# Stores of a two-layer convolution sequence: all 128 partitions in one transfer, queues taking turns by rows

## The chip, the cores and the metric

The kernel runs on 8 cores of one Trainium2 chip, each with its own two of the 16 images; the cores exchange nothing. The metric is the device time of the slowest core in microseconds. The profile shows one execution, on that core.

## What is computed

Layer 0 is a spectral convolution (a Hartley transform, a mix of the lowest 20 x 20 modes over the channels, the transform back), a Gaussian blur over all four axes and a mask that keeps the low half of the column frequencies' positions. Layer 1 is a residual block of two 3 x 3 convolutions with batch norm and PReLU. Cut to what matters:

```python
# x: (16, 64, 128, 128)
x_ht = dht_2d(x)
out_ht[:, :, :20, :20] = compl_mul2d(x_ht[:, :, :20, :20], w1)
x = gaussian_smoothing_4d(dht_2d(out_ht) / (H * W)) * mask
out = _prelu(_bn(_conv3x3(_bn(x, 0), w1), 1), a1)
out = _prelu(_bn(_conv3x3(out, w2), 2) + x, a2)
```

## The kernel before

Each core has B = 2 images of 64 channels and 128 x 128 pixels. The program is written out by hand, one list of instructions per engine, with semaphores between them; nothing reorders it. In the first part SyncE's queue loads the images and their neighbours in pieces of 640 KB through a ring of buffers, and TensorE transforms them; then come the mix of modes, with its weights over the same ring, and the way back. In the last part each image is convolved in G = 9 steps, each of which gives four pairs of output columns.

The result of a core is put together in `obuf`, 128 partitions by 2 images by 64 rows by 128 columns: partition 64t + c holds channel c, and of the image's 128 rows the half t (t = 0 the upper, 1 the lower), so one partition holds 64 rows of 128 floats of each image. ScalarE (line 604) and VectorE (line 913) write the computed columns there, step by step. The columns that the mask leaves constant, 36 to 93, GpSimd fills by copying one finished column (line 462), in FILL = 4 parts of 16 rows for each image; after each part it raises `mid_ready` (image 0) or `last_mid_ready` (image 1). Image 0's fills stand among GpSimd's work for the steps of image 1.

The stores go from `obuf` to DRAM by `store_rows` (lines 320 to 324), 16 rows of one half of the image each, 64 partitions of 8 KB, 512 KB in all. For image 0 SyncE's queue waits for a fill and then issues two stores, one for each half (lines 354 to 358). For image 1 it waits for all four fills and for ScalarE's columns (line 360 and 361) and issues the four stores of the upper half; ScalarE's own queue, behind its last column, waits for the fills and for both engines' columns and issues the four of the lower half (lines 677 to 681). SyncE ends with a wait for all stores (line 365). In the profile SPq and ACTq are the queues of SyncE and ScalarE, and `out_dram<-obuf` at L323 is a store.

Of the kernel before, what the change touches and what calls it, by code (L numbers as in the profile page):

```python
# [12 lines left out]
CORES, IMAGES, C, N, K = 8, 16, 64, 128, 20  # L13
B = IMAGES // CORES
# [61 lines left out]
G = 9  # L76
# [29 lines left out]
FILL = 4  # L106
# [17 lines left out]
def conv_seq_kernel(nc, x, wmix, wconv, pcol, prow, fwd, f2tab, cblur, ytab, lift, rowfun, ident, out):  # L124
    with ExitStack() as ctx:
        def sem(name):
            return ctx.enter_context(nc.semaphore(name))

        def sb(name, shape, dt=F32, stack=ctx):
            return stack.enter_context(nc.sbuf_tensor(name, shape, dt))  # L130
# [60 lines left out]
        obuf = sb("obuf", [128, B, C, N])  # L191
# [73 lines left out]
        cols_out = [sem(f"cols_out_{e}") for e in ("act", "dve")]  # L265
        mid_ready = sem("mid_ready")
        v_lo_repeated = sem("v_lo_repeated")
        stored = [sem(f"stored{s}") for s in range(B)]
# [48 lines left out]
                    dst = obuf[half * C:(half + 1) * C, b, :, w0 + par:w0 + par + 2 * ne - 1:2]  # L317
                    yield dst.rearrange("p h e -> p e h"), src, SIGN2[par * C:(par + 1) * C]

        def store_rows(engine, b, t, rows):  # L320

            dst = out[b][:, t * C + rows.start:t * C + rows.stop, :]
            engine.dma_start(dst.rearrange("c h w -> c (h w)"),  # L323
                             obuf[t * C:(t + 1) * C, b, rows].rearrange("p h w -> p (h w)")).then_inc(stored[b], 16)

        @block.sync
        def _(sp):
            def load(n):

                src = x[n] if n < NX else wmix[:, (n - NX) * XL:(n - NX + 1) * XL]  # L330
                for h, (i0, i1) in enumerate(LAST_PIECES if n == NX - 1 else X_PIECES):
                    part = slice(i0 * XW, i1 * XW)
                    if n >= XR and h < XS:

                        sp.wait_ge(x_lo_ready, XS * (n - XR) + h + 1 + (h > 0 and n - XR == NX - 1))
                    landed = x_last_in if h == XS else x_in[n % XR][h]
                    sp.dma_start(ring[:, n % XR, part], src[:, part]).then_inc(landed, 16)  # L337

            sp.dma_start(fwd_sb[:, :], fwd).then_inc(fwd_in, 16)
            sp.dma_start(ident_sb[:, :], ident).then_inc(ident_in, 16)  # L340
            for n in range(NX):
                load(n)
            for dst, src in ((pcol_sb[:, :], pcol), (prow_sb[:, :, :], prow)):
                sp.dma_start(dst, src).then_inc(norm_in, 16)
            sp.dma_start(f2_sb[:, :], f2tab).then_inc(f2_in, 16)
            for n in range(NX, NX + WCUT):
                load(n)
            for dst, src in ((w_f[:, :, :, :], wconv), (rowfun_sb[:, :, :], rowfun)):
                sp.dma_start(dst, src).then_inc(prep_in, 16)
            for dst, src in ((cblur_sb[:, :], cblur), (ytab_sb[:, :], ytab), (lift_sb[:, :], lift)):  # L350
                sp.dma_start(dst, src).then_inc(consts_in, 16)


            for part in range(FILL):
                sp.wait_ge(mid_ready, part + 1)
                rows = slice(part * C // FILL, (part + 1) * C // FILL)
                for t in range(2):
                    store_rows(sp, 0, t, rows)

            sp.wait_ge(last_mid_ready, FILL)  # L360
            sp.wait_ge(cols_out[0], G * B)
            for part in range(FILL):
                store_rows(sp, B - 1, 0, slice(part * C // FILL, (part + 1) * C // FILL))
            for b, count in enumerate((2 * FILL, 2 * FILL)):
                sp.wait_ge(stored[b], 16 * count)

        @block.gpsimd
# [108 lines left out]
        def _(act):  # L476
# [10 lines left out]
            for n in range(NX):  # L487
                if n >= 2:

                    act.wait_ge(x_used, n - 1)  # L490
                for part, _, landed in x_pieces(n):
                    act.wait_ge(*landed)
                    act.activation(x_hi[:, n % 2, part], ring[:, n % XR, part], ACT.Copy).then_inc(x_hi_ready, 1)  # L493
                if n > 0:
                    take_rows(n - 1)
# [14 lines left out]
            for k in range(KH // 2):  # L510

                act.wait_ge(mix_full, k + 1)
                for p in range(2):
                    rows = slice(p * C, (p + 1) * C)
# [162 lines left out]
            act.wait_ge(last_mid_ready, FILL)  # L677
            for written in cols_out:
                act.wait_ge(written, G * B)
            for part in range(FILL):  # L680
                store_rows(act, B - 1, 1, slice(part * C // FILL, (part + 1) * C // FILL))

        @block.vector
        def _(dve):
# [702 lines left out]
```

## Time and profile before

| | us |
|---|---|
| median of 3 runs | 339.15 |
| the profiled execution's own time | 339.44 |
| its span, slowest core (core 2) | 337.9 |
| spans of the other cores | 335.6 to 337.8 |
| TensorE busy in the span | 292.0 (86%) |
| VectorE, ScalarE, GpSimd busy | 243.2, 211.8, 112.9 |
| DMA share of the chain of waits | 27% |

The span runs from the first to the last instruction of the core; the own time has what lies around it too, 1.5 us. The busy shares are means over stages with different limits: the DMA share of the chain is the loads of the first half.

### The profile page before, as it was taken

The numbers are of one execution on the slowest core, as the hardware profiler recorded it, in microseconds if no ns is written. First come the engines' busy times: TensorE is split into PE (matmuls) and PEld (weight loads), VectorE is DVE, ScalarE is ACT, GpSimd is POOL, SyncE is SP. The second block draws the span as 40 slices with busy tenths as digits, with TensorE's granted clock in tenths as the row PEclk, the third lists the DMA queues.
The fourth block names the chain that finished last, engine by engine and source line by source line (L and its number), as shares of the span: only waits on it lengthen the run. The fifth ranks groups of instructions, "written<-read, shape, count | busy, mean of one in ns | idle before, by whom it ended". The sixth has DMA issues, their size and how long they took to land.

```text
span 337.9 us, 6931 instructions; the slowest of 8 cores (335.6 to 337.9 us)
## 1 busy us (share of the span) xinstructions
PE 292.0 (86%) x2328; PEld 279.6 (83%) x2328; DVE 243.2 (72%) x355; ACT 211.8 (63%) x316; POOL 112.9 (33%) x124
## 2 busy tenths in 40 slices
PE   0799889989999989999999999999999999959400
PEld 0799889989998989899998899999999998949300
DVE  0588778878888979656565358997787888979900
ACT  2666667667677767211025568899998998766500
POOL 8000000000000000032586048465564479998400
PEclk9999999999999999999999999999999999997955
DMA  7999999999999999996000000000000036740087
GB/s 172 328 339 331 331 336 339 327 327 338 335 326 342 336 327 316 334 327 226 10 2 2 1 0 2 2 0 4 2 0 0 3 63 170 172 98 2 1 239 258
DMA packets 13546, 59.70 MB, mean 177 GB/s; under 512 B 1740, under 2 KB 2504, under 8 KB 12488
## 3 DMA queue, kind: packets, MB, share of 16 engines
q1 hardware_dynamic: 13192, 57.16, 52.5%
q10 hardware_dynamic: 320, 2.10, 1.9%
q8 instruction: 20, 0.33, 0.4%
q14 instruction: 14, 0.11, 0.1%
HBM read 50.87 MB, written 8.39 MB: 175 GB/s over the span
## 4 chain that ended last, share of the span: by engine, by line
PE 42%; DMA 27%; DVE 8%; POOL 7%; issue 6%; ACT 4%; SPq 2%; DVEq 0%; POOLq 0%; ACTq 0%
DMA ring<-in_x_dram 27%; PE bank L1186 8%; PE bank L1054 7%; PE bank L1136 6%; PE bank L1017 5%; PE bank L1172 3%; PE bank L1102 3%; PE bank L1037 3%; DVE x_lo L747 3%; PE bank L1023 2%; PE bank L1211 2%; ACT x_hi L493 2%; POOL v_f L385 2%; SPq L337 2%; DVE obuf L913 2%
## 5 line engine op out<-in xcount | busy, mean ns | idle before, releaser
L747 DVE TENSOR_TENSOR x_lo<-ring,x_hi 128x1280 fp32r<-128x1280 f32 (+1 forms) x65 | 95.0, 1468 | 19.8 <-ACT x_hi L493 18.8
L493 ACT ACTIVATE x_hi<-ring 128x1280 fp32r<-128x1280 f32 (+1 forms) x65 | 81.8, 1259 | 41.1 <-DMA ring<-in_x_dram 40.6
L1017 PE MATMUL bank<-x_hi,fwd_split 128*80 128x256 f32 x640 | 86.1, 285 | 16.5 <-ACT x_hi L493 16.1
L1017 PEld LDWEIGHTS bank<-x_hi,fwd_split 128*80 128x80 f32 x640 | 77.2, 151 | 21.1 <-issue 20.7
L299 POOL TENSOR_TENSOR xx<-hbuf 64x40 f32<-64x40 f32 (+1 forms) x8 | 2.7, 338 | 141.7 <-ACT hbuf L504 138.8
L1186 PE MATMUL bank<-v_hi,w_hi 128*128 128x256 f32 x144 | 43.0, 299 | 6.2 <-DVE v_lo L859 2.9
L604 ACT ACTIVATE obuf<-y,coef 64x256 f32<-64x256 f32 (+2 forms) x56 | 39.1, 698 | 8.9 <-DVE y L887 7.4
L1023 PE MATMUL bank<-x_lo,fwd_split 128*80 128x256 f32 x320 | 44.2, 284 | 0.0
L1186 PE MATMUL bank<-v_hi,w_lo 128*128 128x256 f32 x144 | 40.8, 284 | 0.0
L1186 PE MATMUL bank<-v_lo,w_hi 128*128 128x256 f32 x144 | 40.8, 284 | 0.0
L1023 PEld LDWEIGHTS bank<-x_lo,fwd_split 128*80 128x80 f32 x320 | 37.3, 148 | 0.0
L1186 PEld LDWEIGHTS bank<-v_hi,w_hi 128*128 128x128 f32 x144 | 27.8, 193 | 7.6 <-issue 7.3
L383 POOL TENSOR_TENSOR v_f<-act_f 128x512 f32<-128x512 f32 x18 | 22.3, 1240 | 21.6 <-DVE act_f L844 21.6
L393 POOL TENSOR_TENSOR pq<-m 128x256 f32<-128x256 f32 x18 | 20.4, 1132 | 26.1 <-ACT m L628 23.9
L1186 PEld LDWEIGHTS bank<-v_lo,w_hi 128*128 128x128 f32 x144 | 27.9, 193 | 0.3
L1186 PEld LDWEIGHTS bank<-v_hi,w_lo 128*128 128x128 f32 x144 | 27.7, 192 | 0.0
L859 DVE TENSOR_TENSOR v_lo<-v_f,v_hi 128x1024 fp32r<-128x1024 f32 x18 | 25.4, 1413 | 1.4 <-ACT v_hi L617 0.9
L844 DVE SCALAR_TENSOR_TENSOR act_f<-neg,coef,bank 128x512 f32<-128x512 f32 x18 | 13.4, 744 | 13.8 <-ACT neg L598 13.8
L1054 PE MATMUL bank<-xx,ring 128*128 128x112 f32 x200 | 22.5, 275 | 0.0
L1054 PEld LDWEIGHTS bank<-xx,ring 128*128 128x128 f32 x200 | 22.4, 192 | 0.0
L737 DVE COPY tbuf<-bank 128x160 f32<-128x160 f32 x32 | 14.4, 450 | 8.8 <-PE bank L997 8.8
L617 ACT ACTIVATE v_hi<-v_f 128x1024 fp32r<-128x1024 f32 x18 | 19.0, 1056 | 2.2 <-PE bank L1211 1.6
(133 smaller groups left out, 506.2 us busy)
## 6 DMA issues: line engine op xcount, KB each, us to landing
ring<-in_x_dram SPq DMA_DIRECT2D x63, 640.0 KB, 16.8
ring<-in_wmix_dram SPq DMA_DIRECT2D x10, 640.0 KB, 19.9
out_dram<-obuf SPq DMA_DIRECT2D x12, 512.0 KB, 5.8
out_dram<-obuf ACTq DMA_DIRECT2D x4, 512.0 KB, 11.0
w_f<-in_wconv_dram SPq DMA_DIRECT2D x1, 768.0 KB
f_sb<-in_f2tab_dram SPq DMA_DIRECT2D x1, 487.0 KB, 19.0
ring<-in_x_dram SPq DMA_DIRECT2D x1, 384.0 KB, 16.5
prow_sb<-in_prow_dram SPq DMA_DIRECT2D x1, 320.0 KB, 17.5
```

The costliest lines, as they stand in the source:

```text
L383: pool.tensor_tensor(v[:, :, 0:4:3, :], a[:, :, 0:N].rearrange("p e (h s) -> p e s h", s=2), a[:, :, 2:2 + N].rearrange("p e (h s) -> p e ...
L393: pool.tensor_tensor(pq[:, :, 0], m12[:, :, 0], m12[:, :, 1], ALU.add)
L493: act.activation(x_hi[:, n % 2, part], ring[:, n % XR, part], ACT.Copy).then_inc(x_hi_ready, 1)
L604: last = act.activation(dst, src, ACT.Copy, scale=sign)
L617: last = act.activation(v_hi[:, at:at + 4], v_f[:, (G * b + j) % AR], ACT.Copy)
L747: dve.tensor_tensor(x_lo[:, n % 2, part], ring[:, n % XR, part], x_hi[:, n % 2, part].bitcast(F32), ALU.subtract).then_inc(x_lo_ready, 1)
L859: last = dve.tensor_tensor(v_lo[:, at:at + 4], v_f[:, n % AR], v_hi[:, at:at + 4].bitcast(F32), ALU.subtract)
L1017: pe.matmul(full, fwd_split[:, t, i * NF:i * NF + BF], x_hi[:, n % 2, i * XW:(i + 1) * XW], start=i + t == 0, stop=False)
L1023: last = pe.matmul(full, fwd_split[:, 0, i * NF:i * NF + BF], x_lo[:, n % 2, i * XW:(i + 1) * XW], start=False, stop=i == BI - 1)
L1054: last = pe.matmul(flat[:, at:at + MIX_WIDE], ring[:, n % XR, m * 128:(m + 1) * 128], xx[cut][:, x_at:x_at + MIX_WIDE], start=True, stop=True)
L1136: last = pe.matmul(bank[:, z_bank(b, n), 0:12 * NP], w[:, 2 * kh + t, :], v[:, 12 * k + t:12 * k + t + 12, :], start=m == 0, stop=m == len ...
L1186: last = pe.matmul(halves[m], w[:, 2 * m + t, :], v[:, at:at + 4, m, :], start=t == 0 and k == 0 and m == ms[0], stop=t == 1 and k == 2 an ...
```

## The change

A store covers both halves of the image at once: 16 rows of each half, all 128 partitions of `obuf`, 1 MB. On the DRAM side the address is therefore written as half, channel, then 16 rows of 128 floats. For image 0 SyncE's queue issues one store after each fill in place of two. For image 1 SyncE's queue takes parts 0 and 2 and ScalarE's takes parts 1 and 3; SyncE's now waits for both engines' columns. The final wait counts four stores per image.

```diff
--- before.py
+++ after.py
@@ -317,11 +317,12 @@
                     dst = obuf[half * C:(half + 1) * C, b, :, w0 + par:w0 + par + 2 * ne - 1:2]
                     yield dst.rearrange("p h e -> p e h"), src, SIGN2[par * C:(par + 1) * C]
 
-        def store_rows(engine, b, t, rows):
-            dst = out[b][:, t * C + rows.start:t * C + rows.stop, :]
-            engine.dma_start(dst.rearrange("c h w -> c (h w)"),
-                             obuf[t * C:(t + 1) * C, b, rows].rearrange("p h w -> p (h w)")).then_inc(stored[b], 16)
+        def store_rows(engine, b, rows):
+            dst = out[b].rearrange("c (t h) w -> t c h w", t=2)[:, :, rows, :]
+            engine.dma_start(dst.rearrange("t c h w -> t c (h w)"),
+                             obuf[:, b, rows].rearrange("p h w -> p (h w)")).then_inc(stored[b], 16)
 
         @block.sync
         def _(sp):
@@ -354,14 +355,14 @@
             for part in range(FILL):
                 sp.wait_ge(mid_ready, part + 1)
                 rows = slice(part * C // FILL, (part + 1) * C // FILL)
-                for t in range(2):
-                    store_rows(sp, 0, t, rows)
+                store_rows(sp, 0, rows)
 
             sp.wait_ge(last_mid_ready, FILL)
-            sp.wait_ge(cols_out[0], G * B)
-            for part in range(FILL):
-                store_rows(sp, B - 1, 0, slice(part * C // FILL, (part + 1) * C // FILL))
-            for b, count in enumerate((2 * FILL, 2 * FILL)):
+            for written in cols_out:
+                sp.wait_ge(written, G * B)
+            for part in range(0, FILL, 2):
+                store_rows(sp, B - 1, slice(part * C // FILL, (part + 1) * C // FILL))
+            for b, count in enumerate((FILL, FILL)):
                 sp.wait_ge(stored[b], 16 * count)
 
         @block.gpsimd
@@ -677,8 +678,8 @@
             act.wait_ge(last_mid_ready, FILL)
             for written in cols_out:
                 act.wait_ge(written, G * B)
-            for part in range(FILL):
-                store_rows(act, B - 1, 1, slice(part * C // FILL, (part + 1) * C // FILL))
+            for part in range(1, FILL, 2):
+                store_rows(act, B - 1, slice(part * C // FILL, (part + 1) * C // FILL))
 
         @block.vector
         def _(dve):
```

SyncE's queue from the last loads on, before (the shape is that of the DRAM side; a semaphore stands in brackets where the queue waits for it; the two stores of `mid_ready` stand there four times, three of them are left out):

```order
L349 DMA rowfun_sb<-in_rowfun_dram 126x384
L351 DMA cblur_sb<-in_cblur_dram 128x128
L351 DMA ytab_sb<-in_ytab_dram 128x264
L351 DMA lift_sb<-in_lift_dram 126x128
L323 DMA out_dram<-obuf 64x2048 [waits mid_ready]
L323 DMA out_dram<-obuf 64x2048
...
L323 DMA out_dram<-obuf 64x2048 [waits last_mid_ready,cols_out_act]
L323 DMA out_dram<-obuf 64x2048 x3
L125 UNCONDITIONAL_BRANCH [waits stored0,stored1]
```

and now (line numbers are one higher from `store_rows` on):

```order
L350 DMA rowfun_sb<-in_rowfun_dram 126x384
L352 DMA cblur_sb<-in_cblur_dram 128x128
L352 DMA ytab_sb<-in_ytab_dram 128x264
L352 DMA lift_sb<-in_lift_dram 126x128
L324 DMA out_dram<-obuf 2x64x2048 [waits mid_ready] x4
L324 DMA out_dram<-obuf 2x64x2048 [waits last_mid_ready,cols_out_act,cols_out_dve]
L324 DMA out_dram<-obuf 2x64x2048
L125 UNCONDITIONAL_BRANCH [waits stored0,stored1]
```

Two stores behind each wait have become one with an outer dimension of 2, and the first store of image 1 waits for one more semaphore, `cols_out_dve`.

The end of ScalarE's queue, before (`m` is an evacuation of convolution sums; the last two columns stand four times, two of them are left out):

```order
L628 ACTIVATE m<-bank 128x512 [waits m12_full,pq_ready]
L604 ACTIVATE obuf<-y,coef 64x4x64 [waits y3_ready]
L604 ACTIVATE obuf<-y,coef 64x4x64
...
L323 DMA out_dram<-obuf 64x2048 [waits last_mid_ready,cols_out_act,cols_out_dve]
L323 DMA out_dram<-obuf 64x2048 x3
L125 UNCONDITIONAL_BRANCH
```

and now:

```order
L629 ACTIVATE m<-bank 128x512 [waits m12_full,pq_ready]
L605 ACTIVATE obuf<-y,coef 64x4x64 [waits y3_ready]
L605 ACTIVATE obuf<-y,coef 64x4x64
...
L324 DMA out_dram<-obuf 2x64x2048 [waits last_mid_ready,cols_out_act,cols_out_dve]
L324 DMA out_dram<-obuf 2x64x2048
L125 UNCONDITIONAL_BRANCH
```

Four stores of 64 rows have become two of 2 x 64 rows, behind the same wait.

## Rows read from the trace of the kernel before

**Rows 1.** The page: DMA share and GB/s in 40 slices of 8.45 us
```profile
DMA  7999999999999999996000000000000036740087
GB/s 172 328 339 331 331 336 339 327 327 338 335 326 342 336 327 316 334 327 226 10 2 2 1 0 2 2 0 4 2 0 0 3 63 170 172 98 2 1 239 258
```

**Rows 2.** Chain of waits, its last step: start us, duration us, engine, line
```profile
320.29 0.72 ACT obuf L604
```

**Rows 3.** Waits of SyncE's queue: us in total, times, longest us
```profile
SPq L355 <- POOL obuf L462: 144.1, 4, 129.2
...
SPq L365 <- DMA out_dram<-obuf: 10.8, 1, 10.8
```

**Rows 4.** Time line of GpSimd, its first and fourth fill: start us, us
```profile
274.24 1.06 POOL L462 COPY obuf<-obuf 128x928 f32<-128x928 f32 x1 [2.19 <-ACT obuf L604]
...
292.63 1.12 POOL L462 COPY obuf<-obuf 128x928 f32<-128x928 f32 x1
```

**Rows 5.** Stretches of the span: engines' busy us, PEclk, DMA share, GB/s
```profile
275.00:276.00 1.00, 1.00 (x11) 1.00 (x10) 1.00 (x2) 1.00 (x4) 1.00 (x2) 1.00 0.00 0
276.00:277.00 1.00, 1.00 (x11) 1.00 (x10) 1.00 (x1) 0.92 (x2) 1.00 (x2) 1.00 0.60 131
277.00:279.00 2.00, 2.00 (x20) 2.00 (x19) 1.92 (x3) 1.94 (x4) 1.86 (x2) 1.00 1.01 197
300.00:321.00 21.00, 14.04 (x100) 13.36 (x98) 19.49 (x27) 12.03 (x19) 14.80 (x14) 0.92 0.01 1
322.00:325.00 3.00, 0.00 (x0) 0.00 (x0) 0.00 (x0) 0.00 (x0) 0.00 (x0) 0.50 0.99 216
327.00:334.00 7.00, 0.00 (x0) 0.00 (x0) 0.00 (x0) 0.00 (x0) 0.00 (x0) 0.50 1.01 355
335.00:337.00 2.00, 0.00 (x0) 0.00 (x0) 0.00 (x0) 0.00 (x0) 0.00 (x0) 0.50 0.31 131
337.00:338.00 1.00, 0.00 (x0) 0.00 (x0) 0.00 (x0) 0.00 (x0) 0.00 (x0) 0.50 0.00 0
```

**Rows 6.** The page: packets by size, and by queue
```profile
DMA packets 13546, 59.70 MB, mean 177 GB/s; under 512 B 1740, under 2 KB 2504, under 8 KB 12488
...
q1 hardware_dynamic: 13192, 57.16, 52.5%
q10 hardware_dynamic: 320, 2.10, 1.9%
q8 instruction: 20, 0.33, 0.4%
q14 instruction: 14, 0.11, 0.1%
```

**Rows 7.** DMA issues: queue, count, KB each, median us to landing
```profile
ring<-in_x_dram SPq DMA_DIRECT2D x63, 640.0 KB, 16.8
ring<-in_wmix_dram SPq DMA_DIRECT2D x10, 640.0 KB, 19.9
out_dram<-obuf SPq DMA_DIRECT2D x12, 512.0 KB, 5.8
out_dram<-obuf ACTq DMA_DIRECT2D x4, 512.0 KB, 11.0
...
rowfun_sb<-in_rowfun_dram SPq DMA_DIRECT2D x1, 189.0 KB
...
lift_sb<-in_lift_dram SPq DMA_DIRECT2D x1, 63.0 KB
pcol_sb<-in_pcol_dram SPq DMA_DIRECT2D x1, 7.0 KB, 13.2
```

**Rows 8.** Issues of the stores: duration ns min/median/max, first and last start
```profile
L323 SPq DMA_DIRECT2D out_dram<-obuf x12: 466/594/2287, 275.4 to 324.4; - x12
L323 ACTq DMA_DIRECT2D out_dram<-obuf x4: 557/1684/2398, 321.1 to 325.2; - x4
...
DMA to landing us min/median/max: 4.3/6.4/12.4
```

## The prediction

> **What bounds the kernel now.** I read the slices of the span first, to see where the DMA engines are busy and where they stand still. They load at 316 to 342 GB/s up to about 150 us, do almost nothing for 13 slices of 8.45 us (110 us), move image 0's results at 63 to 172 GB/s in the four slices from 270 us on, stop, and are busy once more in the last two slices [rows 1]. So stores touch the time at one place only, the end. The chain of waits shows that place: its last compute step is ScalarE's column write, which starts at 320.29 us and takes 0.72, so it ends at 321.0 [rows 2]. What is left until 337.9 us is the store of image 1: 16.9 us in which no engine computes and SyncE ends on a 10.8 us wait for a transfer [rows 3]. Image 0 is different: SyncE waits there for GpSimd's fills, not for the DMA engines [rows 3, 4], and the stretch from 300 to 321 us moves 1 GB/s [rows 5], so today its four pairs of stores are done 21 us before image 1 needs the queues. That slack is the cover to watch.
>
> Then the stretches, for the rate of a DMA engine, since the change is about nothing else. The column "DMA share" is the mean over 16 engines, so GB/s divided by 16 times the share is the rate of one working engine. While a store of 64 partitions is alone on the way (277 to 279 us) all 16 engines are busy and move 197 GB/s: 197 / (16 x 1.01) = 12.2 GB/s each. With both halves of image 1 on the way (327 to 334 us) it is 355 / (16 x 1.01) = 22.0 GB/s each. In the last stretch (335 to 337 us), where on average only 16 x 0.31 = 5 engines still work, it is 131 / 5.0 = 26.4 GB/s each [rows 5]. The fewer the engines, the faster one of them goes, and 26.4 is the most that any of these rows shows.
>
> **How many engines a store uses.** Each store has to be cut into pieces for the engines, and the packet counts show how. ScalarE's queue did four stores of 512 KB in 320 packets and 2.10 MB [rows 6, 7]: 80 packets for each, of which 64 are the 64 rows of 8 KB and 16 are almost empty. One small packet per engine that took part, then: 16 of 16. All 101 issues together (97 on SyncE's queue, 4 on ScalarE's: the 92 in the shown rows and nine more, one each) would give 101 x 16 = 1616 small packets, and the load of pcol has 128 rows of 56 bytes, 1744 in all. The page counts 1740 under 512 B [rows 6], with both instruction queues moving packets of 8 KB or more. Four are missing. Exactly two loads have a row count that 16 does not divide: rowfun and lift, of 126 rows (189.0 KB at 1,536 bytes and 63.0 KB at 512) [rows 7]. If each went to 14 engines, as 126 = 14 x 9, the count comes out to the packet. So a transfer is cut along its outermost dimension, into the largest number of equal parts up to 16 that this dimension allows, and no transfer of this kernel goes below that dimension for more parts.
>
> The changed store is the first one here whose two sides disagree. In SBUF it is 128 rows of 8 KB. In DRAM it must name half t before channel c to follow the partition order (partition 64t + c), and t and c do not merge into one dimension, so it is built as 2 x 64 x 2048: outermost dimension 2. A cut that both sides can make at the same place is the cut in two: engine one takes the 64 rows of the upper half of the image, engine two those of the lower half. I expect each 1 MB store to run on 2 engines and not on 16.
>
> The Trainium skill (DMA: Bandwidth & Descriptors, section Why a DMA increments its semaphore by 16 and not by 1) states this cut: the number of engines is the largest one up to 16 that divides the slowest dimension of both sides, as the instruction carries it. For the 126-row loads that rule gives 14, and the count above agrees; by it the sum below stands. The same page's Rules for kernel authors speak for the change's idea: one transfer of 128 partitions in place of two disjoint halves; where all 16 engines took part that would be the first rival's time.
>
> **The change part by part.**
> - *Fewer, larger issues.* 16 stores of 512 KB become 8 of 1 MB; SyncE issues 6 where it issued 12, ScalarE 2 where it issued 4. An issue took 0.5 to 2.4 us of queue time [rows 8]; nothing else stands on SyncE then, and ScalarE has no work behind its stores. Worth nothing in time.
> - *SyncE now also waits for VectorE's columns.* ScalarE's queue has the same wait today and its first issue is at 321.1 us, as soon as its own last column is done [rows 2, 8]. Cost nothing. GpSimd's fills are not touched.
> - *Bytes per engine.* One store puts 64 x 8,192 = 524,288 bytes on each of 2 engines. At 26.4 GB/s that is 19.9 us (19.86); at 22.0 GB/s 23.8 us; at 12.2 GB/s 43.0 us. I take 19.9, from the stretch with the fewest engines at work, which is nearest to 2. The 12.2 belongs to 16 engines that read the same 64 partitions; here the two engines read different halves, and when both halves were read the rate was already 22.0. So 19.9 and 23.8 are the ends that I keep, and 43.0 becomes a rival.
> - *Image 0.* Today nothing of it reaches the end. First packets come between 276 and 277 us, taken as 276.5 [rows 5]; fills end at 275.3, 282.3, 288.1 and 293.8 us (the first and the last of the four are shown) [rows 4]. The next store is thus always issued before the last one is through (7 us at most against 19.9), and the two engines never pause: four stores end at 276.5 + 4 x 19.86 = 355.9 us. The 21 us of slack is gone and 35 us more.
> - *Image 1.* Issued at 321 us as before, its four stores stand on the same two engines, SyncE's behind image 0 in one queue and ScalarE's beside it in the other. The two queues share the engines, so turns do not change the sum: four more x 19.86 = 79.4 us, until 435.3 us.
> - *The sum.* 276.5 + 8 x 19.86 = 435.4 us. Today packets end at 337 and the span at 337.9 [rows 5]: + 0.9 gives a span of 436.3. The profiled execution's own time was 339.44 us, 1.5 more than its span and 0.3 above the median of 339.15, which is within rounding here: **438 us**. With 23.8 us per store it is 276.5 + 190.6 + 2.4 = 470. Compute is finished by 321 us in either case, and the loads by 169 [rows 1], so nothing else can be late.
>
> **The rivals.**
> 1. *All 16 engines* (not slower). If the cut follows SBUF's 128 rows alone, or goes on into the 64 channels, each store reads all partitions with all engines from the start. For it: 128 is divisible by 16, as in the loads. Against it: the 126-row loads stayed at 14 engines though their rows could have been cut further. Image 1 then moves 4.19 MB at 355 GB/s in 11.8 us from 322 on, ends at 333.8 + 0.9 = 334.7 in place of 337.9, at best 3.2 us saved; part of today's loss is the uneven finish at 335 to 337 us, which may stay. Between 336 and 339, **337 us**, under 1% and so no change that can be measured: about 2% is what a timing of this kernel can tell. It decides from the point where a store has more than about 8 engines: 8 x 26.4 = 211 GB/s is 19.9 us for image 1, 345 us.
> 2. *Two engines, but another two for each queue.* SyncE's six stores run back to back: 276.5 + 6 x 19.86 = 395.7, ScalarE's two end earlier; **398 us**. No row tells which engines a transfer of fewer than 14 takes.
> 3. *Two engines, moving on to other ones with each store.* Then image 0 is done in time and image 1's four stores run side by side: 322 + 19.9 + 2.4 = **344 us**, inside 2%.
> 4. *Two engines at the slow rate*, if whatever held 16 engines to 12.2 GB/s also holds two: 276.5 + 8 x 43.0 + 2.4 = **623 us**.
>
> **How the numbers follow.** Two engines, the same for all stores: 0.84, since 101 transfers fit the outermost cut to the packet and none shows a finer one. Rival 1: 0.09, what I leave for the one thing that no row shows, two sides that disagree. Rivals 2 and 3: 0.03 each. Rival 4: 0.01. The forecast is 438 us. Its own range reaches from 434 (the first packet and the tail read a little high) to 472 (the other rate end, rounded up); I give it 0.80 of the 0.84, and since the rest lies on both sides far away, that is the range. Slower by over 2%: 0.84 + 0.03 + 0.01 = 0.88. Within 2%: rivals 1 and 3, less a little, 0.11. Faster by over 2% needs a time under 332.4, more than the whole best saving of rival 1: 0.01.
>
> **What would show it.** In the changed profile the DMA share should be 2 of 16, about 0.12, without a break from 276 us to the end, at about 53 GB/s, and the first store should land 20 to 22 us after its issue where today's land in 4 to 12 [rows 8]. Packets under 512 B should fall from 1740 by 16 x 16 and rise by 8 x 2, to 1500. Image 0's last store should end near 356 us. The compute part up to 321 us should stay as it is. I am wrong if the share near 290 us is close to 1 (rival 1), if ScalarE's stores are done before SyncE's by tens of us at twice the share (rival 2), or if share times 16 rises from 2 to 8 within image 0 (rival 3).

## The result and the profile after

The changed kernel takes 436.8 us (median of 6 runs, 435.9 to 437.3) beside 339.7 us for the kernel before: ratio 1.285, 95% interval 1.282 to 1.288, so 97 us slower. The profiled execution took 436.64 us with a span of 435.1 us.

The page of the changed kernel, its DMA share and GB/s in 40 slices (10.88 us each here), its packets and its two store queues; these lines answer to [rows 1, 6]:

```profile
DMA  7999999999999950000000000011111111111111
GB/s 187 335 339 337 331 337 321 334 338 333 338 323 316 340 186 2 2 1 2 2 0 3 2 0 2 31 54 53 55 53 54 53 54 53 54 53 53 53 53 50
DMA packets 13306, 59.70 MB, mean 137 GB/s; under 512 B 1500, under 2 KB 2264, under 8 KB 12248
...
q1 hardware_dynamic: 13012, 57.16, 38.7%
q10 hardware_dynamic: 260, 2.10, 1.1%
```

From the first store on the rate is flat at 53 to 55 GB/s and the share is a 1 in every slice to the end, where before it went up to 258 GB/s and came back to nothing in between. Packets under 512 B are 1500, 240 fewer; ScalarE's queue has the same 256 rows of 8 KB but 4 small packets in place of 64, two for each of its two stores.

Stretches of the changed kernel (busy us of the engines, granted clock, DMA share, GB/s), to be held against [rows 5]:

```profile
276.00:277.00 1.00, 1.00 (x11) 1.00 (x11) 1.00 (x2) 1.00 (x3) 1.00 (x1) 1.00 0.04 16
277.00:279.00 2.00, 2.00 (x20) 2.00 (x19) 1.92 (x3) 1.87 (x4) 1.86 (x3) 1.00 0.15 49
...
300.00:321.00 21.00, 14.91 (x103) 14.01 (x102) 19.38 (x27) 11.87 (x19) 15.09 (x15) 0.91 0.13 55
322.00:355.00 33.00, 0.00 (x0) 0.00 (x0) 0.00 (x0) 0.00 (x0) 0.00 (x0) 0.50 0.13 53
...
360.00:430.00 70.00, 0.00 (x0) 0.00 (x0) 0.00 (x0) 0.00 (x0) 0.00 (x0) 0.50 0.13 54
...
434.00:436.00 2.00, 0.00 (x0) 0.00 (x0) 0.00 (x0) 0.00 (x0) 0.00 (x0) 0.50 0.02 8
```

A share of 0.13 is 2 engines of 16, always at work; 53 to 54 GB/s is some 27 GB/s each. The stretch from 300 to 321 us, which moved 1 GB/s before, now moves 55 and is still image 0's. Between 322 us and the end no engine computes. The last compute step of the chain answers to [rows 2] and has hardly moved:

```profile
320.47 0.72 ACT obuf L605
```

The issues of the stores (ns min/median/max, first and last start) and SyncE's last wait answer to [rows 8, 3]:

```profile
L324 SPq DMA_DIRECT2D out_dram<-obuf x6: 516/12810/38496, 275.7 to 343.8; - x6
L324 ACTq DMA_DIRECT2D out_dram<-obuf x2: 536/834/1131, 321.3 to 322.5; - x2
```

```profile
SPq L366 <- DMA out_dram<-obuf: 52.4, 2, 47.7
```

An issue on SyncE's queue, at most 2.3 us before, now takes up to 38.5 us, and the last of its six goes out at 343.8 us only. The last four of them (start us, us):

```profile
288.43 6.46 SPq L324 DMA_DIRECT2D out_dram<-obuf  x1
294.99 19.16 SPq L324 DMA_DIRECT2D out_dram<-obuf  x1
321.32 22.46 SPq L324 DMA_DIRECT2D out_dram<-obuf  x1
343.83 38.50 SPq L324 DMA_DIRECT2D out_dram<-obuf  x1
```

They return at 294.9, 314.2, 343.8 and 382.3 us. The small packets that close SyncE's first four stores stand in the trace at 297.0, 316.6, 347.6 and 386.7 us, so each issue returns 2 to 4.5 us before the store two ahead of it is through. ScalarE's two issues at 321.3 and 322.5 us, on the same two engines, took at most 1.1 us. That fits a queue that holds its next issue while its own stores drain; it was not tried by itself. The 386.7 us is also the end of image 0: behind its last issue, at 382.3 us, SyncE waits 52.4 - 47.7 = 4.7 us more for image 0 and then 47.7 us for image 1.

### The profile page after: what moved, and what is told of

Same layout as the page of the kernel before. It is cut to its first block, busy times and chain, and to the rows that moved or that the text cites. A ratio compares the mean times of both kernels' runs of the same rounds, so it can differ in the third digit from the quotient of the medians.

```text
span 435.1 us, 6924 instructions; the slowest of 8 cores (432.5 to 435.1 us)
## 1 busy us (share of the span) xinstructions
PE 293.7 (68%) x2328; PEld 280.8 (65%) x2328; DVE 242.8 (56%) x355; ACT 211.9 (49%) x316; POOL 112.8 (26%) x124
## 3 DMA queue, kind: packets, MB, share of 16 engines
HBM read 50.87 MB, written 8.39 MB: 136 GB/s over the span
## 4 chain that ended last, share of the span: by engine, by line
PE 32%; DMA 21%; DVE 6%; POOL 6%; issue 4%; ACT 3%; SPq 0%; DVEq 0%; POOLq 0%; ACTq 0%
DMA ring<-in_x_dram 21%; PE bank L1187 6%; PE bank L1055 5%; PE bank L1137 5%; PE bank L1018 4%; PE bank L1173 2%; DVE x_lo L748 2%; PE bank L1103 2%; PE bank L1038 2%; ACT x_hi L494 2%; PE bank L1212 2%; POOL v_f L386 1%; PE bank L1024 1%; PE bank L1149 1%; DVE obuf L914 1%
## 5 line engine op out<-in xcount | busy, mean ns | idle before, releaser
L748 DVE TENSOR_TENSOR x_lo<-ring,x_hi 128x1280 fp32r<-128x1280 f32 (+1 forms) x65 | 94.7, 1467 | 19.7 <-ACT x_hi L494 19.0
L394 POOL TENSOR_TENSOR pq<-m 128x256 f32<-128x256 f32 x18 | 19.2, 1064 | 26.1 <-ACT m L629 25.5
```

Source lines behind the costliest of these rows:

```text
L394: pool.tensor_tensor(pq[:, :, 0], m12[:, :, 0], m12[:, :, 1], ALU.add)
L748: dve.tensor_tensor(x_lo[:, n % 2, part], ring[:, n % XR, part], x_hi[:, n % 2, part].bitcast(F32), ALU.subtract).then_inc(x_lo_ready, 1)
```

## The experiments

The theory: a store runs on as many engines as the outermost dimension of both its sides allows, and the changed store's DRAM side starts with a 2. The rivals: the turns of the queues cost the time; a DRAM side of three dimensions, or a 1 MB store of 128 partitions, is slow in itself; only one of the two images costs. All diffs but those of the two one-image kernels and of the 128-row one are against the kernel before.

**The turns alone** (stores of one half, as before):

```diff
-            sp.wait_ge(cols_out[0], G * B)
-            for part in range(FILL):
-                store_rows(sp, B - 1, 0, ...part...)
+            for written in cols_out:
+                sp.wait_ge(written, G * B)
+            for part in range(0, FILL, 2):
+                for t in range(2):
+                    store_rows(sp, B - 1, t, ...part...)
```

(ScalarE's queue likewise, with parts 1 and 3.)

> The stores of the kernel before (64 rows of 8 KB, one half of the image), but for image 1 SyncE's queue takes parts 0 and 2 of both halves and ScalarE's parts 1 and 3: the turns by rows alone. Theory (two engines per store, because the DRAM side's outermost dimension is 2): every store keeps 16 engines, 339 us within 2%, share near 1.0 while image 1 is stored. Rival (the turns of the two queues cost the time): well over 400 us.

Measured: 343.5 us, ratio 1.010 (1.006 to 1.014). The turns are not the loss, but they are not free either. The wait for VectorE's columns, which the edit gives SyncE too, has no part in that: both queues issue their first store of image 1 at 321.1 us, as before. Its stretches while image 1 is stored:

```profile
322.00:325.00 3.00, 0.00 (x0) 0.00 (x0) 0.00 (x0) 0.00 (x0) 0.00 (x0) 0.50 1.04 218
325.00:327.00 2.00, 0.00 (x0) 0.00 (x0) 0.00 (x0) 0.00 (x0) 0.00 (x0) 0.50 0.99 197
327.00:334.00 7.00, 0.00 (x0) 0.00 (x0) 0.00 (x0) 0.00 (x0) 0.00 (x0) 0.50 1.00 247
```

All 16 engines are busy, but from 327 to 334 us they move 247 GB/s where the kernel before moved 355 [rows 5]. With the turns by rows both queues begin with the upper half; the 197 / (16 x 0.99) = 12.4 GB/s per engine of the second row is what the prediction read for one half alone, so it fits that the halves stay apart for longer. That reason is argued from these rows, not isolated.

**The outermost dimension alone**, three kernels. The bytes, partitions and row lengths of every store are those of the kernel before; only the order in which the DRAM side names the channels is split, so the channels land in another order than the reference's:

```diff
-            engine.dma_start(dst.rearrange("c h w -> c (h w)"),
+            engine.dma_start(dst.rearrange("(c a) h w -> a c (h w)", a=16),   # and 8, and 2
```

> The stores of the kernel before, with the DRAM side written as 16 x 4 x 2048 (channels land in a permuted order; bytes and rows are the same). Theory: 16 divides the outermost 16 and the 64 partitions, so all 16 engines, 339 us within 2%. Rival (a DRAM side of three dimensions is slow in itself): towards 437 us.

> The stores of the kernel before, with the DRAM side written as 8 x 8 x 2048 (channels land in a permuted order). Theory: 8 engines, DMA share at most 0.5 while stores run; image 1 puts 524,288 bytes on each engine, 19.9 us at 26.4 GB/s and 43 us at 12.2 GB/s: 344 to 367 us. Rival (any outermost count above 2 gets all engines): 339 us.

> The same with the DRAM side as 2 x 32 x 2048 (channels land in a permuted order). Theory: two engines, 262,144 bytes on each for a store, 16 stores one after another; at 26.4 GB/s each 9.9 us and 438 us in all; if the two engines, which now read partitions 32 apart in step, get the 12.2 GB/s of 16 engines on one half, 21.5 us each and up to 623 us. DMA share 0.12 to the end. Rival (three dimensions slow in themselves): the same time as with 16 x 4. Rival (only the 1 MB stores of 128 partitions are slow): 339 us.

Measured: 338.5 us with 16 (ratio 0.995, 0.993 to 0.998), 350.3 us with 8 (1.031, 1.025 to 1.037), 440.6 us with 2 (1.296, 1.290 to 1.302); the kernels with 8 and 2 ran twice each. Three dimensions as such cost nothing; the count of the first one sets the time, also for stores of 512 KB and 64 partitions. The packets and the stretches, with 16:

```profile
DMA packets 13546, 59.70 MB, mean 177 GB/s; under 512 B 1740, under 2 KB 2504, under 8 KB 12488
```

```profile
327.00:334.00 7.00, 0.00 (x0) 0.00 (x0) 0.00 (x0) 0.00 (x0) 0.00 (x0) 0.50 1.01 370
```

with 8:

```profile
DMA packets 13418, 59.70 MB, mean 172 GB/s; under 512 B 1612, under 2 KB 2376, under 8 KB 12360
```

```profile
322.00:325.00 3.00, 0.00 (x0) 0.00 (x0) 0.00 (x0) 0.00 (x0) 0.00 (x0) 0.50 0.49 112
...
334.00:337.00 3.00, 0.00 (x0) 0.00 (x0) 0.00 (x0) 0.00 (x0) 0.00 (x0) 0.50 0.50 210
```

and with 2:

```profile
DMA packets 13321, 59.69 MB, mean 136 GB/s; under 512 B 1516, under 2 KB 2280, under 8 KB 12264
```

```profile
277.00:279.00 2.00, 2.00 (x20) 2.00 (x19) 1.91 (x3) 1.87 (x4) 1.86 (x3) 1.00 0.16 33
284.00:286.00 2.00, 2.00 (x18) 2.00 (x17) 2.00 (x3) 1.68 (x3) 2.00 (x2) 1.00 0.13 53
...
340.00:420.00 80.00, 0.00 (x0) 0.00 (x0) 0.00 (x0) 0.00 (x0) 0.00 (x0) 0.50 0.13 53
```

The share is 1.0, 0.5 and 0.13: 16, 8 and 2 engines. The small packets say it to the last one: 16 stores with 8 packets fewer each are 1740 - 128 = 1612, with 14 fewer each 1740 - 224 = 1516. The Trainium skill (DMA: Bandwidth & Descriptors, Why a DMA increments its semaphore by 16 and not by 1) has the count of engines as the largest number up to 16 that divides the slowest dimension of both sides; these three kernels and the changed one agree, at 16, 8 and 2.

The slow end that was allowed for two engines 32 partitions apart shows at the start of the first store only: 33 / (16 x 0.16) = 13 GB/s each from 277 to 279 us, then 53 / (16 x 0.13) = 25 while the same store still runs (its two small packets stand in the trace at 288.8 and 289.9 us). The 1.1 us between them fit two engines that have fallen out of step; that this ended the slow stretch is argued, not shown.

**128 partitions with all engines**, against the changed kernel. The DRAM side is taken in memory order, one dimension of 128:

```diff
-            dst = out[b].rearrange("c (t h) w -> t c h w", t=2)[:, :, rows, :]
-            engine.dma_start(dst.rearrange("t c h w -> t c (h w)"),
+            dst = out[b].rearrange("c (t h) w -> (c t) h w", t=2)[:, rows, :]
+            engine.dma_start(dst.rearrange("p h w -> p (h w)"),
```

> The changed kernel with the DRAM side written as 128 rows of 64 rows of the image in memory order, so one dimension of 128 (the rows of a half land in another half's place; bytes, rows of 8 KB and partitions are those of the changed kernel). Theory: 128 on both sides gives 16 engines; image 1's 4.19 MB go at 355 GB/s, 336 to 339 us, which is what the change is worth where no engine is lost. Rival (stores of 128 partitions and 1 MB are slow in themselves): 437 us.

Measured: 336.3 us, ratio 0.989 (0.986 to 0.992) to the kernel before.

```profile
DMA packets 13418, 59.70 MB, mean 178 GB/s; under 512 B 1612, under 2 KB 2376, under 8 KB 12360
```

```profile
277.00:279.00 2.00, 2.00 (x20) 2.00 (x19) 2.00 (x2) 1.87 (x4) 2.00 (x2) 1.00 0.62 262
...
325.00:327.00 2.00, 0.00 (x0) 0.00 (x0) 0.00 (x0) 0.00 (x0) 0.00 (x0) 0.50 1.07 446
327.00:334.00 7.00, 0.00 (x0) 0.00 (x0) 0.00 (x0) 0.00 (x0) 0.00 (x0) 0.50 1.01 373
```

The small packets are again 16 for each store: 1740 less 256 for the sixteen stores of before, and 128 for eight. The same 1 MB, 8 KB rows and turns of the queues, and nothing is slow: 262 / (16 x 0.62) = 26.4 GB/s per engine for a store that is alone, more than twice the 12.2 of a half [rows 5], and image 1 is all but out by 334 us. This is about what the change would be worth without the lost engines, 1.1%; the order in which the rows reach DRAM differs too, which alone was worth 0.5% with 16 x 4. It puts the rows of a half in another place, so it is no replacement. The Trainium skill's advice to use one transfer of 128 partitions for two halves (DMA: Bandwidth & Descriptors, Rules for kernel authors) agrees with these 1.1% where 16 engines take part; with two, the change costs 28%.

**One image at a time**, against the changed kernel:

```diff
-                store_rows(sp, 0, rows)          # second kernel: image 0 as before
+                for t in range(2):
+                    store_half(sp, 0, t, rows)
```

(The first kernel uses `store_half`, the store of the kernel before, for image 1 on both queues.)

> The changed stores for image 0 alone; image 1 is stored as before, in halves. Theory (image 0's cover is gone with two engines): its four stores take 4 x 19.6 us from 276.9 on, to 355 us, and the same two engines then still owe their sixteenth of image 1, 9.9 us each: 365, with the end some 368 us. Rival (image 0 stays hidden beside the compute and only image 1 costs): 339 us.

> The changed stores for image 1 alone; image 0 is stored as before, in halves. Theory: four stores of 19.6 us on two engines from 322.3 us on, the end at 322.3 + 78.4 + 2.4 = 403 us, 34 us under the changed kernel. Rival (image 0 costs nothing): 437 us.

Measured, with two runs each and ratios to the kernel before: 375.8 us with image 0 alone (1.106, 1.100 to 1.112) and 404.8 us with image 1 alone (1.191, 1.185 to 1.198). Both images cost, image 0 although it is stored beside the compute. Image 1 alone came out 2 us over what was expected, image 0 alone 8 us over. The issues with image 0 alone:

```profile
L324 SPq DMA_DIRECT2D out_dram<-obuf x4: 512/3555/19157, 275.6 to 294.9; - x4
L329 SPq DMA_DIRECT2D out_dram<-obuf x4: 1240/2362/21417, 321.3 to 346.3; - x4
L329 ACTq DMA_DIRECT2D out_dram<-obuf x4: 561/1744/2601, 321.3 to 325.4; - x4
```

and its last stretches:

```profile
360.00:370.00 10.00, 0.00 (x0) 0.00 (x0) 0.00 (x0) 0.00 (x0) 0.00 (x0) 0.50 0.13 42
370.00:374.00 4.00, 0.00 (x0) 0.00 (x0) 0.00 (x0) 0.00 (x0) 0.00 (x0) 0.50 0.09 20
```

SyncE's four stores of image 1, which need all 16 engines, were held behind image 0: one issue took 21.4 us and the last started at 346.3 in place of some 324 us. At the end two engines work alone and at 42 / (16 x 0.13) = 20 and 20 / (16 x 0.09) = 14 GB/s each, not at 26.4. If their share of image 1's halves went at 12.2 GB/s it would take 21.5 us in place of 9.9 and the span would end at 276.9 + 78.4 + 21.5 + 0.9 = 378 in place of 366; it ended at 374.0. So the slow rate of the halves covers the 8 us if it held for most of them, but why two engines alone should be as slow as 14 GB/s stays open.

**Shorter stores for image 1**, an attempt to start it faster within the layout:

```diff
-            for part in range(FILL):
-                store_rows(sp, B - 1, 0, slice(part * C // FILL, (part + 1) * C // FILL))
+            for part in range(2 * FILL):
+                store_rows(sp, B - 1, 0, slice(part * C // (2 * FILL), (part + 1) * C // (2 * FILL)))
```

(ScalarE's queue likewise, with the lower half.)

> The kernel before with image 1 stored in eight stores per queue of 8 rows of one half each, 256 KB, rows of 4 KB. If the slow start of image 1 (216 GB/s in the first 3 us, one half alone on the way) is a whole store long, shorter stores mix the halves sooner: 337 to 339 us. If the smaller rows and twice as many issues cost more than that: over 341 us.

Measured: 338.9 us, ratio 0.997 (0.995 to 0.9995). From 325 to 327 us the kernel before and this one move

```profile
325.00:327.00 2.00, 0.00 (x0) 0.00 (x0) 0.00 (x0) 0.00 (x0) 0.00 (x0) 0.50 0.98 258
325.00:327.00 2.00, 0.00 (x0) 0.00 (x0) 0.00 (x0) 0.00 (x0) 0.00 (x0) 0.50 1.00 346
```

that is, the rate of both halves together is reached sooner. It is the fastest kernel here that keeps the layout, by 0.3%; the interval ends just under 1, so the gain is barely told from none.

## Where the prediction held and where it did not

The forecast was 438 us (434 to 472), the measurement 436.8.

- *Two engines per store*, read from four missing small packets: shown by the changed kernel's 1500 small packets and its share of 0.13, and isolated by the three kernels that change only the outermost count. The first store was through at 297.0 us, 21.4 us after its issue, as said.
- *The rate of one engine*, 26.4 GB/s from the stretch with the fewest engines: the first packets of the stores start at 276.9 us and the last small ones stand at 434.5, so the eight stores took 157.6 us, 19.7 each where 19.86 was assumed, and 8.39 MB in that time are 26.6 GB/s for each of two engines. With 0.6 us behind them the span is 435.1, where the sum had 436.3. The number held; the reason given for it, that fewer engines go faster, held only in part. Sixteen engines went at 26.4 GB/s each too when one store read all 128 partitions, and two engines went at 14 to 20 at the end of the kernel with image 0 alone, when only stores of one half were left. So that the five-engine stretch had the right rate was partly luck. The other end that was kept, 22.0 GB/s and 470 us, was far off. In the stretch that it comes from, 327 to 334 us, the 128-partition stores on 16 engines have 373 / (16 x 1.01) = 23.1; what lowers the rate there was not tried.
- *Image 0's cover*: gone, as forecast, but the time named for it missed. Its last store was to end near 356 us and ended at 386.7: from 322 us on ScalarE's stores of image 1 are served beside it on the same two engines, so what was left of image 0 took about twice as long. The forecast had the two queues share the engines, but did not take that off image 0's rate. The end does not depend on it, since the eight stores have the same sum in any order. The kernel with image 0's stores alone is 37 us slower, that with image 1's alone 66 us; 102 together where the whole change costs 97.
- *The issues worth nothing*: the result stands, since nothing but further stores follows them on SyncE, but the step was wrong about their length. They were assumed at 0.5 to 2.4 us and took up to 38.5. In the kernel with image 0 alone this held back four stores, though there too the two engines set the end.
- *SyncE's wait for VectorE's columns*: nothing, as forecast; both queues issue their first store of image 1 at 321.3 us, and SyncE's stood behind image 0 anyway.
- *The rivals.* All 16 engines, priced at 337 us, cost 336.3 us in the kernel that has them, inside 2% of before as said, though its 1.1% is a little more than the saving under 1% that was allowed for, and its interval lies clear of 1. Other engines for each queue, or for each store, are excluded: ScalarE's stores were through at 404.1 us, 30 us before SyncE's, which is one half of the sign named for rival 2, but the other half did not come: the share stays at 0.13 while both queues have stores out, and it is 0.13 within image 0 too, where rival 3 wanted a rise to 8 engines. The slow rate for two engines showed only with stores of one half: for some microseconds with an outermost 2, and at the end of the kernel with image 0 alone. The point from which a store has enough engines, 8 and 345 us, was not run with 128 partitions; 8 engines on halves took 350.3 us, since those stores begin at 112 / (16 x 0.49) = 14 GB/s per engine.

## What to carry to other kernels

Before joining two transfers into a larger one, write down the outermost dimension of both sides as the transfer will carry them: if 16 does not divide both, engines are lost (an outermost 8 left 8 of them here, an outermost 2 left 2), and a transfer that was hidden can become the end of the kernel. Count the small packets of the page against the number of issues; a difference of four was enough to see the rule. A half of the partitions costs rate too, but here that is worth 1.1% at most, against 28% for the engines.

## What the runs showed of the hardware

- One DMA engine moved 26.6 GB/s when two stored both halves (8.39 MB in 157.6 us) and 26.4 when 16 read all 128 partitions with one store out (262 GB/s at 0.62), but 12.2 when 16 read 64 partitions. The Trainium skill (SBUF — State Buffer, Door 1: The DMA port swizzle) has 64 partitions reach half of the ports; the factor of two agrees, the ports themselves no run here shows.
- A store's issue can hold its queue: 12.8 us in the median and 38.5 at most on SyncE's queue with two engines per store, 0.5 to 2.4 before. Each long one returned 2 to 4.5 us before the store two ahead of it in its own queue was through.
- With the same stores of one half, the turns of the queues by rows in place of halves cost 1.0% (343.5 us).
- The order in which the 64 channels go to DRAM, with the same engines and bytes, gave 338.5 us in place of 340.1, ratio 0.995; why was not tried.
